# Operands formed in attention's last turn by VectorE alone, a spare place for the second half's first operand, and w2's first tiles loaded early

## The edit

1. The feed forward's tensors are given fixed places (`place`), and its first loads, left operands and right operands move into attention's last turn (the `enter_` functions). SP issues them at the turn's start, once the last projection is done.
2. All four differences of the rows are DVE's; POOL's `right_sums` is gone.
3. The normalising, turning and storing of the last rows moves into the feed forward's first tiles (`finish_`); its transposes come after tile 1 and use two other PSUM banks.
4. `b11` of the second half has its own place (`spare`). The merged tile does its second product first; the next half's first weights are formed during the last whole tile; R11 and R12 are loaded ahead of a store.
5. w2's tiles 0 and 1 are loaded at tile 24 and unpacked in tiles 40 and 41, tiles 2 and 3 are loaded in tile 42; six of the sixteen blocks of x2 are loaded at the end of tile 42, four at the merged tile's end, and six after the second hidden chunk.

```diff
     def turn_sync(sp, b, own, cross, ahead, post):
         c = b - 1
+        if not own:
+            sp.wait_ge(s["x_done"], 2 * NB)
+            sp.wait_ge(s["xt_stored"], HALF * 16)
+            enter_sync(sp)
         if post:
             post_store(sp, b)
...
+    def enter_sync(sp):
+        sp.dma_start(shift[:, :], shifts).then_inc(s["shifts"], 16)
+        load13(sp, 0)
+        for at in (R11, R12, R22, R21):
+            load_right(sp, 0, at)
+        load13(sp, 1)
+    def enter_gpsimd(pool):
+        left_sums(pool, 0)
+    def enter_scalar(act, part):
+        if part == 0:
+            right_high(act, 0, 0)
+            left_high(act, 0, A11)
+            right_high(act, 0, 1)
+        else:
+            right_high(act, 0, 2)
+            left_high(act, 0, S1)
+            right_high(act, 0, 3)
+            right_high(act, 0, 4)
+    def enter_vector(dve, part):
+        if part == 0:
+            dve.wait_ge(s["shifts"], 16)
+            unpack13(dve, 0)
+            difference1(dve, 0)
+            left_low(dve, 0, A11)
+            right_low(dve, 0, 0)
+            right_low(dve, 0, 1)
+            difference2(dve, 0)
+        elif part == 1:
+            difference4(dve, 0)
+            right_low(dve, 0, 2)
+        else:
+            left_low(dve, 0, S1)
+            difference3(dve, 0)
...
         if own:
             residual(0)
+        if not own:
+            enter_vector(dve, 0)
         if cross:
             dve.wait_ge(s["n_done"], c + 1)
...
+        if not own:
+            enter_vector(dve, 1)
...
             last.then_inc(s["y_scaled"], 1)
+        if not own:
+            enter_vector(dve, 2)
...
+                    if u == 0:
+                        left_low(dve, 0, S2)
+                        right_low(dve, 0, 3)
+                        left_low(dve, 0, A12)
+                        right_low(dve, 0, 4)
+                        left_low(dve, 0, S3)
+                        right_low(dve, 0, 5)
+                        left_low(dve, 0, S4)
+                        left_low(dve, 0, A22)
+                        right_low(dve, 0, 6)
+                        finish_vector(dve)
+                    elif u == NT:
+                        difference1(dve, 1)
+                        right_low(dve, 1, 0)
+                        gate_merged(WHOLE, 0)
+                        right_low(dve, 1, 1)
+                        difference2(dve, 1)
+                        gate_merged(WHOLE, 1)
+                        difference4(dve, 1)
+                        right_low(dve, 1, 2)
+                        right_low(dve, 1, 3)
+                        difference3(dve, 1)
+                        right_low(dve, 1, 4)
+                        right_low(dve, 1, 5)
+                        right_low(dve, 1, 6)
+                    unpack13(dve, v)
...
+                    if u == 0:
+                        for j in (S2, A12, S3):
+                            left_high(act, 0, j)
+                        snap(0, 0)
+                        right_high(act, 0, 5)
+                        left_high(act, 0, S4)
+                        left_high(act, 0, A22)
+                        snap(0, 1)
+                        right_high(act, 0, 6)
+                        left_high(act, 1, A11)
...
+                    if u == WHOLE:
+                        finished(sp)
+                        sp.wait_ge(s["ab_done"], base(WHOLE))
+                        load_right(sp, 1, R11)
+                        load_right(sp, 1, R12)
+                    store(u - 1)
+                    if u == WHOLE:
+                        load_right(sp, 1, R22)
+                        load_right(sp, 1, R21)
+                    if u == NT + 2:
+                        load2(0)
+                        load2(1)
+                    if u == TILES - 2:
+                        load2(2)
+                        load2(3)
+                        load_hidden(0)
+                        sp.wait_ge(s["ab_done"], base(TILES - 1))
+                        for t in range(6):
+                            load_acc(t)
+                store(TILES - 1)
+                sp.wait_ge(s["ab_done"], base(TILES))
+                for t in range(6, 10):
+                    load_acc(t)
+                load_hidden(1)
...
+                    multiply(bank_b, terms(u, 0, t1) + terms(u, 0, b11[hf]) + terms(u, 1, b22), used=3 * HK)
+                    pe.wait_ge(s["h0_done"], u - 1)
+                    multiply(chain[u % 2], terms(u, 0, b11[hf]) + terms(u, 1, b21))
```

More of the change, by code:

```diff
@@ L1046, in feed_forward_phase, with right @@
     R21, R22, R11, R12 = 2, 3, 4, 5
[L1047 to L1049 removed]
+    b11 = [(plain[0], plain[1]), (spare[0], spare[1])]
+    b21, b22, t1 = [(plain[2 * i], plain[2 * i + 1]) for i in range(1, 4)]
+    t2, t3, t4 = (zone[0], zone[1]), (zone[2], zone[5]), (zone[3], zone[4])
+    def right(hf):
+        return [b11[hf], t1, t2, b21, t3, b22, t4]
     def merged(u):
@@ new lines, in unpack, with loads, unpack13 @@
+    def unpack(w, kinds, done):
+        for kind, at in kinds:
+            last = nc.vector.tensor_scalar(w[:, at], w[:, at], shift[:, 2 * kind:2 * kind + 1],
+                                           shift[:, 2 * kind + 1:2 * kind + 2], ALU.logical_shift_left,
+                                           ALU.arith_shift_right)
+        last.then_inc(done, 1)
+    def loads(v, mat):
+        return sum(not (mat and merged(u)) for u in range(v % 2, v + 1, 2))
+    def unpack13(dve, v):
+        for mat in range(1 if merged(v) else 2):
+            w = words[v % 2][:, mat, :]
+            dve.wait_ge((w1_in, w3_in)[mat][v % 2], 16 * loads(v, mat))
+            if mat == 0:
+                dve.wait_ge(s13_in[v % 2], 16 * loads(v, 0))
+            unpack(w, ((0, slice(0, D)),), s["shifted"])
+            dve.wait_ge(s["shifted"], whole_before(v) + v + mat + 1)
+            dst, src = [a.rearrange("p (k n) -> p k n", k=KT) for a in (w.bitcast(F32), w)]
+            scale = sc13[v % 2][:, mat, :].unsqueeze(1).to_broadcast([P, KT, P])
+            nc.vector.tensor_tensor(dst, src, scale, ALU.mult).then_inc(scaled[mat], 1)
@@ new lines, in left_high, with left_low @@
+    def left_high(act, v, j):
+        if merged(v) or j in (A11, A12):
+            act.wait_ge(scaled[0], v + 1)
+        elif j == A22:
+            act.wait_ge(scaled[1], whole_before(v) + 1)
+        else:
+            act.wait_ge(s["summed"], 4 * whole_before(v) + {S1: 1, S2: 2, S3: 3, S4: 4}[j])
+        if room_for(v, j):
+            act.wait_ge(s["ab_done"], room_for(v, j))
+        nc.scalar.activation(ring_hi[:, slot(v, j), :], source(v, j), ACT.Copy).then_inc(s["w_hi"], 1)
+    def left_low(dve, v, j):
+        dve.wait_ge(s["w_hi"], base(v) + j + 1)
+        at = slot(v, j)
+        nc.vector.tensor_tensor(ring_lo[:, at, :], source(v, j), ring_hi[:, at, :].bitcast(F32),
+                                ALU.subtract).then_inc(s["w_lo"], 1)
@@ new lines, in _ @@
+                    if merged(v) and v + 1 < TILES:
+                        left_high(act, v + 1, A22)
+                    if u == 1:
+                        finish_scalar(act, rows_bank)
+                w2_high(0)
+                hidden_high(0)
+                w2_high(1)
+                w2_high(2)
+                silu_merged(TILES - 1, 0)
+                w2_high(3)
+                silu_merged(TILES - 1, 1)
+                for m in range(CHUNKS2 * SETS):
+                    if m + 1 < CHUNKS2 * SETS:
+                        hidden_high(m + 1)
+                    if 4 + m < NT:
+                        w2_high(4 + m)
```

1004 lines of the change are left out of this document (483 added, 521 removed).

## What the kernel has to compute

```python
x = x + _L0_attn_ref(_layernorm(x, axis=-1), ...)
x = x + _L0_xattn_ref(_layernorm(x, axis=-1), ctx_4096, ctx_4096, ...)
x = x + _L0_ffn_ref(_layernorm(x, axis=-1), w1, s1, w2, s2, w3, s3)

W1 = dequant_q40(w1, s1, hidden, dim)
W3 = dequant_q40(w3, s3, hidden, dim)
W2 = dequant_q40(w2, s2, dim, hidden)
a = jnp.einsum('bsd,hd->bsh', x, W1)
b = jnp.einsum('bsd,hd->bsh', x, W3)
h = jax.nn.silu(a) * b
return jnp.einsum('bsh,dh->bsd', h, W2)
```

## Where the time went without the edit

| | us |
|---|---|
| median of 3 runs | 3293.26 (3288.9 to 3293.31) |
| the profiled execution's own time | 3291.72 |
| its span | 3289.7 |
| TensorE busy, mean granted clock | 3027.4, 0.968 |

### Profiler output for the unedited kernel

How to read it: one execution, slowest core, us unless ns; L and a number is a source line. 1 busy time by engine, 2 the same in 40 slices (tenths; PEclk the granted TensorE clock), 3 DMA queues, 4 the chain that set the end, 5 groups by cost and what they waited for, 6 DMA issues and landing times. The chain is left out here.

```text
span 3289.7 us, 40227 instructions
## 1 busy us (share of the span) xinstructions
PE 3027.4 (92%) x14656; PEld 2308.0 (70%) x14656; DVE 1808.2 (55%) x2933; ACT 1178.8 (36%) x2618; POOL 940.9 (29%) x781
## 2 busy tenths in 40 slices
PE   7999998799999999999998389999699996999999
PEld 6888886566666666666655178888588885788887
DVE  5311112466666666666665476665766664455543
ACT  2100000566666665566564233333333332111110
POOL 2100000233333333333343433332533331212221
PEclk9999999899999999999999689999899998999999
DMA  4222222111111111111110222222323224633323
GB/s 144 93 71 74 70 77 101 57 36 48 45 51 46 56 45 54 48 45 45 45 54 30 93 77 84 95 93 77 113 84 103 85 84 116 212 103 94 99 60 119
DMA packets 103341, 256.88 MB, mean 78 GB/s; under 512 B 12352, under 2 KB 18496, under 8 KB 101184
## 3 DMA queue, kind: packets, MB, share of 16 engines
q1 hardware_dynamic: 103232, 255.39, 23.8%
HBM read 181.95 MB, written 73.40 MB: 78 GB/s over the span
## 5 line engine op out<-in xcount | busy, mean ns | idle before, releaser
L1536 PE MATMUL ff_room<-xy,ring_hi 128*128 128x512 f32 x1424 | 358.8, 395 | 40.4 <-DVE xy L1406 25.0
L1536 PEld LDWEIGHTS ff_room<-xy,ring_hi 128*128 128x128 f32 x1424 | 271.3, 191 | 99.1 <-issue 32.9
L284 DVE TENSOR_SCALAR qkv_out<-qkv_acc 128x512 f32<-128x512 f32 x96 | 66.4, 692 | 395.2 <-PE qkv_acc L314 395.2
L1536 PE MATMUL ff_room<-xz,ring_hi 128*128 128x512 f32 x1008 | 252.5, 393 | 29.4 <-DVE xz L1406 29.4
L1445 DVE TENSOR_TENSOR acc<-ff_room,acc 128x512 f32<-128x512 f32 x192 | 130.6, 691 | 227.6 <-PE ff_room L314 220.2
L711 ACT ACTIVATE scores<-scores,neg_max 128x128 f32<-128x128 f32 x512 | 199.2, 390 | 134.0 <-DVE neg_max L496 134.0
L1536 PEld LDWEIGHTS ff_room<-xz,ring_hi 128*128 128x128 f32 x1008 | 191.2, 190 | 70.1 <-issue 30.3
L1410 DVE TENSOR_TENSOR ends<-ends,ff_room 128x512 f32<-128x512 f32 x168 | 115.5, 687 | 212.3 <-ACT ends L1261 198.4
L314 PE MATMUL ff_room<-w_hi,h_hi 128*128 128x512 f32 x704 | 193.4, 393 | 35.2 <-DVE w_lo L1437 28.7
L1226 POOL TENSOR_TENSOR h_lo<-hraw,h_hi 128x2048 fp32r<-128x2048 f32 (+1 forms) x24 | 101.6, 4232 | 413.9 <-ACT h_hi L1322 413.9
L1261 ACT ACTIVATE ends<-ff_room 128x512 f32<-128x512 f32 x126 | 75.3, 598 | 388.4 <-PE ff_room L1536 388.4
(11 more groups left out here) (179 smaller groups left out, 6260.3 us busy)
## 6 DMA issues: line engine op xcount, KB each, us to landing
words<-in_w SPq DMA_DIRECT2D x86, 512.0 KB, 4.8
qkv<-qkv_out SPq DMA_DIRECT2D x96, 256.0 KB, 2.0
hid<-ends SPq DMA_DIRECT2D x88, 256.0 KB, 3.3
hraw<-hid SPq DMA_DIRECT2D x20, 1024.0 KB, 5.1
qk_in<-qkv SPq DMA_DIRECT2D x16, 1024.0 KB, 4.9
w_stage<-in_w_attn SPq DMA_DIRECT2D x56, 256.0 KB, 3.0
words<-in_w SPq DMA_DIRECT2D x88, 128.0 KB, 3.5
sc<-in_s SPq DMA_DIRECT2D x44, 256.0 KB, 4.0
```

Source lines behind the costliest of these rows:

```text
L284: nc.vector.tensor_scalar(res[:, :], acc[:, t % BANKS, :], CLIP, -CLIP, ALU.min, ALU.max).then_inc(clipped, 1)
L1536: last = nc.tensor.matmul(out.rearrange("p (a b) -> p a b", a=SETS), l, r, start=not onto and n == 0, stop=n == len(pairs) - 1, skip_group ...
```

## Measured

The edit saved 2.6% of the run time.

The changed kernel takes 3207.54 us (median of 4 runs, 3205.77 to 3210.03) against 3292.95 before: a ratio of 0.9744, with a 95% interval from 0.9727 to 0.9761. The forecast was 3201 in a range from 3177 to 3229. The profiled execution took 3206.32, with a span of 3204.5; before, 3291.72 and 3289.7.

A forecast was written before the change was run, and what follows sets the result against it. PE was taken to set the pace inside a half and DVE's chain at the starts, so only three starts could give: 38.4 + 20.1 + 32.2 = 90.7 us off 3291.7, forecast 3201, range 3177 to 3229.

The forecast's parts named there:

- The bound: Feed forward: PE sets the pace inside a half, 19.0 us a tile; only the three starts can give anything.
- n_sq late: Attention's last turn: DVE's work in the hole, slowed 4.3 us by POOL's sums, makes `n_sq` 2.6 us late.
- The start of the feed forward: First half's start: PE starts tile 0 at 1855.7, not 1879.6; gain 38.4 us, bounds 29 to 49.
- The new wait: Tile 1: PE's S1 waits 4.8 us for tile 0's third `combine`, with 2.5 us more for cooled PE.
- cold start: PE after idling: it comes back at half rate, one product takes 5.2 in place of 2.7 us, costing 2.5 us.
- The second half's start: From the last whole tile's end through tile 23: 65.6 us instead of 85.7; gain 20.1, bounds 12 to 26.
- w2's start: Last stage's start: the 28.7 us wait goes with w2 loaded and unpacked early; gain 32.2 us, bounds 24 to 40.
- `acc` wait: w2's start: the 6.5 us wait, with DVE queued on w2's tile 4, nearly stays, taken as 5.5 us.
- A: Rival: PE stays fed, third `combine` in time at both starts and w2's tile 4 lands in time; 3182 us, chance 0.12.
- B: Rival: DVE stays behind longer, two more tiles in each half with a wait and cold start; 3227 us, chance 0.13.
- C: Rival: VectorE's work makes attention's tail longer by what it saves, the 38.4 us are lost; 3239 us, chance 0.05.
- D: Rival, slower: TensorE's clock stays at the 1.2 level for many tiles after a start; 3340 us with eight, chance 0.03.

The follow-up runs named there:

- run 4: Changed kernel with POOL's four sums for tile 0 moved out of attention's hole, behind POOL's last addition of attention: 3213.46 us.
- run 6: Changed kernel with the first half's operands still loaded in attention's last turn, but formed only when the feed-forward's block begins: 3225.52 us.
- run 9: Changed kernel with VectorE waiting for POOL's last product of attention before it begins unpacking tile 0: 3207.68 us.
- run 7: Changed kernel with three of the second half's four differences of the right operands given back to POOL: 3214.48 us.
- run 1: Changed kernel with ScalarE's third snap put ahead of the next tile's high parts in tiles 0 and 22: 3198.71 us.
- run 3: Changed kernel with VectorE's unpacking of w2's fifth tile moved from behind the first addition to behind the fifth: 3196.30 us.
- run 8: Changed kernel with run 1, run 2 and run 3 together, first snap ahead of first silu, first half's third difference in the feed-forward's block: 3185.84 us.
- run 2: run 1 with VectorE's second and third combine of these two tiles also ahead of the next tile's low parts: 3197.69 us.
- run 10: run 8 with VectorE waiting for POOL's last product, its work in the hole cut, POOL's sums split, second snap earlier: 3187.45 us.

## Afterwards

### Why the prediction was right, and where it was not

**The bound.** Right for the feed forward. The tiles in between take what they took (361.9 and 361.8 us from tile 2 to the last whole tile's end), and but for the 4.3 us named below the gain lies in the three starts. That TensorE's long single waits are "all on the feed forward's operands" leaves out some that the change doesn't touch: 18.1, 9.3 and 8.9 us in the phases before (`bank_p`, `qkv_turn`, `qkv_acc`), which are 18.0, 9.2 and 9.0 now.

**n_sq late.** Forecast 2.6 us, measured 3.4, and the reason given was not the one that decided. "DVE ends at 1840.3 and `n_sq` is 2.6 late" counted VectorE's queue beside POOL's sums. That queue is as costed: the sums took 4.3 us from VectorE (1.77 for 0.69 on a low part of the ring, 6.63 for 4.49 on two low parts, 3.35 for 2.28 on a difference, against the rows of run 4), the 4.3 that was taken; the unpacking took 0.7 us more, beside POOL's last product. But in the trace VectorE was done 0.54 us before the clamp, and run 4 took the sums away without moving it. What set it was TensorE: VectorE's unpacking made POOL's last product 1.54 us instead of 1.04, TensorE paused 0.5 us longer, and its next products ran longer, 6.71 and 3.30 where runs 6 and 9 have 5.2 and 1.95. The granted clock is 0.55 over the first eight and 0.55 over the sixteen sums; in run 9 it is 0.70 and 1.00. These make 0.5 + 1.5 + 1.35, about 3.4. That half a microsecond of pause goes with this loss stands in all fourteen profiles; why it does, no run shows. VectorE's queue and TensorE's sums happen to end within 0.6 us of each other, and in run 9, with the clock back, VectorE's queue has the clamp at 19.0. That the number came out near is luck.

The Trainium skill's rule on the port that the two engines share (SBUF — State Buffer, SBUF: two separate sides) gave 5.0 us for the four sums. The rows agree in kind: a short instruction loses nearly a whole sum (1.77 us for 0.69, beside a sum that takes 1.26 alone), and run 7 shows the same with larger ones. In size they have 4.3.

**The start of the feed forward.** Forecast 33.7 us behind the reciprocal (1855.7), measured 33.3. The 1.0 us for the engines' meeting is 0.5 by the rows, and the last to arrive is the third difference, 4.43 us beside POOL's `res`.

**The new wait.** Near in what it cost in the end, wrong in place. The step that failed is "PE's S1 of tile 1 needs tile 0's third `combine`": an earlier step needs the third `snap` at A22, and ScalarE issues it behind the same late weights. Forecast 4.8 and 2.5 cold at S1; measured 9.1 and 1.7 at A22, and none at S1. That tile 0 itself stalls, the prediction had named as a sign that its terms are wrong, and there they are. Run 1 took the snap out of the way, and the forecast wait stood there with 4.1. A cold start was taken at 2.5 us; in the changed kernel's feed forward it cost 1.4 to 1.7. In all, tile 2 comes 84.8 us behind the reciprocal instead of 82.5.

**The second half's start.** 14.6 us gained, not 20.1, inside the bounds of 12 to 26. The step "tile 23's S1, possible at 46.1, waits 3.2" is the same mistake: tile 22's A22 waits 4.25 and loses 1.4 to a cold start, in place of S1's 3.2. S3, taken at full clock, started cold too, another 1.7. The edit of run 1 gives about 4.5 of the 5.5 us back. A11 came at 15.3 for 14.0, since the loads of R12 landed at 10.7 us behind the last whole tile, not 9.4, and VectorE had put the difference that needs them first; this counts little, as run 3 has A11 at 14.4 and tile 24 only 0.3 us earlier. That VectorE alone is the better choice here, run 7 shows with 6.7 us.

**w2's start.** 30.3 for 32.2. The `acc` wait was taken at 5.5 and is 7.5, and 0.8 on `w_lo` were left; the stage behind gave about 1.0 more than forecast. The cause of the `acc` wait, the fifth tile in VectorE's queue, is shown by run 3. The list of the change leaves out that w2's packed tiles now have four buffers instead of two; what these are worth alone stays open.

**What nobody forecast** are the 4.3 us ahead of the last turn's reciprocal. From the first to the last of the 128 reciprocals the kernel before takes 1149.95 us; the changed kernel takes 1146.40, and all thirteen profiles with its layout lie between 1146.4 and 1146.6. So 3.4 to 3.6 us belong to the new kernel, and the other 0.7 lie within the scatter of the first reciprocal (670.6 to 674.0). They come a little in each turn, from self attention's output product, whose matmuls are shorter (count; shortest, median and longest in ns; first and last start), before and after:

```profile
L314 PE MATMUL pair_o<-w_hi,oT_lo x224: 390/396/400, 717.5 to 1715.3; 128*128 128x512 f32 x112
L324 PE MATMUL pair_o<-w_hi,oT_lo x224: 389/389/398, 716.7 to 1711.0; 128*128 128x512 f32 x112
```

The code of this product is word for word the same, and only the places of the arrays changed, so the layout is the likely cause; no run moved the arrays alone, so it isn't shown.

**Luck.** Without these 4.3 us the gains make 80.9 of the 90.7 forecast; a gain that was not foreseen made up for part of what fell short. Two of the prediction's bounds don't come out of their terms, 49 (48.3) and 24 (25.2), and neither moves the range by more than about 1 us.

**The rivals.** A (all waits gone) is what run 8 comes to, 3186 for its 3182, and it took reordering the queues. B, C and D did not happen: no wait beyond tile 0 in the first half and tile 22 in the second, a tail 3.8 us longer instead of 38, and in the feed forward the full clock again within a product of every cold start.

### What to carry to other kernels

When work is moved into a hole, follow every queue that waits for the work behind it: here ScalarE's small copy, not the large sums, held TensorE, and lifting it showed the next wait one or two products on. Put what the bottleneck waits for ahead of work for the next tile that is itself late, and a step that waits for a transfer behind the steps that need nothing of it (10 us for a move of one line). VectorE and POOL slowed each other in these rows, so giving one a part of the other's work can cost more than it saves: run 7 lost 6.7 us by it.

### What was not expected of the hardware

A pause of TensorE 0.5 us longer (1.38 for 0.88) cost 2.9 us in the products after it, since the clock stayed low through them: 6.7 for 5.2 us and 3.3 for 1.95, at granted clocks of 0.55 and 0.55 for run 9's 0.70 and 1.00. It is so in all ten profiles with the long pause and in none of the four with the short one. The idle time alone does not decide: ahead of tile 22's S3 TensorE stood idle 2.1 us in five profiles, and S3 then took 4.58 us in the changed kernel, 4.34 and 4.57 in runs 1 and 8, but 2.99 and 2.97 in runs 2 and 10. A long instruction of POOL costs VectorE more than a short one: beside differences of 2048 elements a low part took up to 6.58 us for 2.28, beside sums of 512 some 1.07 us more for each sum. And the same 128 by 512 matmuls of attention's output product took a median of 396 ns in the kernel before and 389 in the changed one, whose arrays lie elsewhere.
